# Attention stage: at a head border, VectorE's positive masks of the second quad come ahead of the old head's sums

**Profile.** How to read it: one execution, slowest core, us unless ns; L and a number is a source line. 1 busy time by engine, 2 the same in 40 slices (tenths; PEclk the granted TensorE clock), 3 DMA queues, 4 the chain that set the end, 5 groups by cost and what they waited for, 6 DMA issues and landing times. The chain is left out here.

```text
span 2256.0 us, 45404 instructions
## 1 busy us (share of the span) xinstructions
PE 2172.2 (96%) x17873; PEld 1438.5 (64%) x17873; DVE 1755.0 (78%) x3659; ACT 1034.5 (46%) x1362; POOL 293.0 (13%) x72
## 2 busy tenths in 40 slices
PE   8999999999999999999999999799997999999996
PEld 3544456444444444444666666588886999999996
DVE  8888885666666666667766676688887899999997
ACT  5443444000000000001556565334375999999995
POOL 0000000000000000000000000000000476665562
PEclk9999999999999999999999999899998999999998
DMA  9878882000000000101766666233351030221211
GB/s 341 274 238 281 252 266 93 29 10 11 19 10 10 19 10 21 36 0 36 215 206 211 207 209 210 74 91 102 92 183 53 20 96 30 75 78 45 82 38 39
DMA packets 206717, 243.17 MB, mean 108 GB/s; under 512 B 10602, under 2 KB 171692, under 8 KB 206508
## 3 DMA queue, kind: packets, MB, share of 16 engines
q1 hardware_dynamic: 206508, 240.46, 33.7%
HBM read 206.80 MB, written 33.62 MB: 107 GB/s over the span
## 5 line engine op out<-in xcount | busy, mean ns | idle before, releaser
L1093 DVE SCALAR_TENSOR_TENSOR acc<-ps,NN,acc 128x256 f32<-128x256 f32 x992 | 426.5, 479 | 194.3 <-PE ps L1127 167.4
L1967 PE MATMUL ps<-V,m_pos 128*128 128x130 f16 x4096 | 481.5, 219 | 24.0 <-DVE m_neg L1799 24.0
L1216 ACT ACTIVATE step<-s_bc,s_less 128x1024 int8<-128x1024 f32 x452 | 475.1, 1134 | 14.9 <-DVE m_neg L1799 13.4
L1969 PE MATMUL ps<-V,m_neg 128*128 128x130 f16 x4096 | 481.1, 221 | 0.0
L1967 PEld LDWEIGHTS ps<-V,m_pos 128*128 128x128 fp8e5 x4096 | 402.0, 98 | 32.9 <-DVE m_neg L1799 32.9
L1969 PEld LDWEIGHTS ps<-V,m_neg 128*128 128x128 fp8e5 x4096 | 392.6, 96 | 0.0
L1127 PE MATMUL ps<-w2hi,HT_hi 128*128 128x512 f16 x1024 | 388.1, 379 | 0.8 <-PEq L272 0.8
L1127 PE MATMUL ps<-w2hi,HT_lo 128*128 128x512 f16 x1024 | 388.1, 379 | 0.0
L1127 PE MATMUL ps<-w2lo,HT_hi 128*128 128x512 f16 x1024 | 388.1, 379 | 0.0
L1712 POOL TENSOR_SCALAR step<-s_bc,s_less 128x1024 int8<-128x1024 f32 x60 | 291.8, 4864 | 489.5 <-DVE m_neg L1799 489.5
L986 PE MATMUL ps<-S,hi 128*128 128x512 f16 x992 | 327.1, 381 | 5.2 <-DVE lo L822 5.2
(11 more groups left out here) (220 smaller groups left out, 2501.9 us busy)
## 6 DMA issues: line engine op xcount, KB each, us to landing
raw<-in_adj_t SPq DMA_DIRECT2D x256, 512.0 KB, 4.8
mask<-m SPq DMA_DIRECT2D x64, 256.0 KB, 5.4
raw<-mask SPq DMA_DIRECT2D x128, 128.0 KB, 2.1
M<-mask SPq DMA_DIRECT2D x32, 512.0 KB, 4.9
w2raw<-in_w SPq DMA_DIRECT2D x32, 256.0 KB, 2.8
xr<-x SPq DMA_DIRECT2D x32, 256.0 KB, 5.5
x<-xn SPq DMA_DIRECT2D x32, 256.0 KB, 4.8
s_bc<-s_rows SPq DMA_DIRECT2D x16, 512.0 KB, 4.0
```

The costliest lines, as they stand in the source:

```text
L1093: dve.scalar_tensor_tensor(acc[:, n], ps[:, n % 8, k * D:(k + 1) * D], weight, acc[:, n], ALU.mult, ALU.add).then_inc(chain, 1)
L1216: return act.activation(net.step[:, g % AHEAD, :, j], net.s_bc[:, h % 2].rearrange("p (r i) -> p r i", i=RB), ACT.Sign, bias=net.s_less[:, ...
L1967: pe.matmul(ps[:, t, 0:W2], m_pos[:, slot, t // 2, j, part].bitcast(F8), V[:, jt, h, 0].rearrange("p q f -> p (q f)"), start=go, stop=stop)
L1969: return pe.matmul(ps[:, t, W2:2 * W2], m_neg[:, slot, t // 2, j, part].bitcast(F8), V[:, jt, h, 1].rearrange("p q f -> p (q f)"), start=F ...
```

**Timings so far.**

| | before |
|---|---|
| median time | 2259.24 us |
| profiled execution, its own time | 2257.76 us |
| its span | 2256.0 us |
| PE busy, DVE busy, ACT busy, POOL busy | 2172.2, 1755.0, 1034.5, 293.0 us |
| PE busy in the window 1990 to 2021 us | 29.95 of 31.00 us |
| DVE idle ahead of the sums L1814, waiting for PE | 15.3 us in total, 27 times |
| shortest, median, longest GpSimd step L1712 (60 of them) | 3.697, 4.320, 11.743 us |

**Reference program.**

```python
def _L3_gnn_ref(x, adj, W, a):            # 4 heads of 64 features
    Wh = jnp.einsum('nd,hdo->nho', x, W)
    s_i = jnp.einsum('nho,ho->nh', Wh, a_src)
    s_j = jnp.einsum('nho,ho->nh', Wh, a_dst)
    e = jax.nn.leaky_relu(s_i[:, None, :] + s_j[None, :, :], NEG_SLOPE)
    e_masked = jnp.where(mask, e, -jnp.inf)      # mask: adj != 0, and the diagonal
    attention = jax.nn.softmax(e_masked, axis=1)
    h_prime = jnp.einsum('ijh,jho->iho', attention, Wh)
    return h_prime.reshape(n, h * fo)
x = _layernorm(x + _L3_gnn_ref(x, adj, L3_gnn_W, L3_gnn_a), axis=-1)
```

**Modification.** In the second quad (`k == 1`) of every head but the first, `leave` of the head before is called between the positive masks and the negative mask. Before, it was called after both masks of the first quad.

```diff
@@ masks(n, b, h, k) @@
                 last.then_inc(pos_ready, 1)
+                if k == 1 and n:
+                    leave(n - 1)
                 dve.scalar_tensor_tensor(
                     words(m_neg[:, slot]), words(step[:, g % AHEAD]), net.full[:].bitcast(U32), words(M[:, k]),
                     ALU.bitwise_xor, ALU.bitwise_and).then_inc(neg_ready, 1)
@@ the loop over heads and quads @@
                         before = heads[n - 1]
-                        if k == 0:
-                            leave(n - 1)
                         if k == 1:
                             factor(n - 1, *before)
```

**Estimate beforehand.** The prediction took VectorE's work as the bound, its idle time as the saving: 9.4 us gained at later borders and the first, about 6 us lost at three first-block borders, net -3.5 us, giving 2255.8 us, range 2250 to 2262.

**After the run.** About level: a run takes 0.32% less time than it did.

The changed kernel takes 2251.47 us (median of 9 runs, 2250.50 to 2254.38) against 2259.42 us (9 runs, 2257.58 to 2260.30): ratio 0.9968, 95% interval 0.9958 to 0.9978, faster by 7.95 us. The profiled execution took 2250.9 us, its span is 2249.1 us (before 2257.76 and 2256.0).

What follows compares the result with a forecast made beforehand.

Steps and rivals of the forecast that it cites:

- The likeliest case, within 0.2%: Whole kernel: time within 0.2% of before, chance 0.5; faster by over 0.2% had 0.37, slower by over 0.2% 0.13.
- both terms of the sum: Whole kernel: 9.4 us saved from VectorE's idle time, about 6 us lost at three first-block borders; together -3.5 us.
- What the moved masks cost TensorE: At a border: first sum ends about 0.7 us after TensorE could begin the new head, without TensorE waiting later in it.
- The gain at the later borders: Eleven borders after heads 4 to 14: VectorE's idle time of 0.46 to 0.88 us each is saved, about 8.5 us.
- The price in the first block: Three borders after heads 1 to 3: VectorE waits about 3.6 us for GpSimd's step, lengthening heads; 5 to 7 us altogether.
- The rival of the prediction: Eleven later borders: positive masks collide with GpSimd, 0.8 us each, eating the gain; near 2264 us, no separate chance given.

**Why the prediction was right, and which step was mis-sized.**

The prediction was 2255.8 us with a range of 2250 to 2262; the kernel went from 2259.42 to 2251.47 us. The range holds the time and the direction is right. The likeliest case, within 0.2%, is not what came: the gain is 0.32% by the ratio, twice the 3.5 us forecast, because both terms of the sum were off in the same direction, the loss more than the gain.

**The main cause.** In the attention stage VectorE stood idle ahead of the old head's sums, 0.31 and 0.53 us at a typical border, waiting for TensorE's last matmuls, and TensorE in turn waited for VectorE's masks later in each head. With the positive masks of the second quad in that gap VectorE hardly idles any more in the heads behind the fifth border: 0.7 us in the ten heads from the fifth to the fifteenth border instead of 8.2, and these heads took 302.35 us instead of 311.44. That VectorE's throughput and not TensorE's start is the limit was tested by putting the sums behind both masks of the second quad: TensorE may then start each head 1.2 us later, and the kernel took 2250.37 us, not 18 us more. ScalarE is close behind: in those ten heads it is busy for 300.8 of 302.35 us (VectorE for 301.7). VectorE never waited for one of its steps there, and ScalarE waited for VectorE three times, 1.2 us in all; so VectorE sets the pace, but a further saving on VectorE alone would soon meet ScalarE.

**What the moved masks cost TensorE was about right.** The prediction let the first sum end 0.7 us after TensorE could have begun the new head, and said that nothing is lost by it. At the ten later borders TensorE waited 5.5 us in all for the sums, 0.55 us each, and the heads became shorter all the same.

**The gain at the later borders was taken about 1 us too small.** The prediction said that about 8.5 us come from the eleven borders after heads 4 to 14 (the idle times there add up to 8.3). It was 9.4 us: 9.1 in the ten heads above and 0.3 in the last head. In those ten heads the idle times that the timeline of the kernel before gives in brackets add up to only 7.5. Such an idle time is counted from the recorded end of the instruction before, but without a wait the next instruction starts about 0.08 us ahead of that end: in the changed kernel a negative mask begins at 1988.08 and lasts 1.27 us, to 1989.35, and the positive masks begin at 1989.28. At 17 waits that is 1.4 us, and 7.5 + 1.4 = 8.9.

**The price in the first block was taken too large; this is the term that was mis-sized.** The prediction said that GpSimd's step for the second quad stands still while VectorE's masks run back to back, and that VectorE would therefore wait 3.6 us for it at each of the three borders after heads 1 to 3: 5 to 7 us in all. The mechanism held, and so did its price where it struck: at the border after head 2 the step took 11.74 us, VectorE waited 3.60 us for it, and the head that ends there took 33.29 us from first sum to first sum instead of 31.01, 2.3 us more where 1.6 to 2.4 had been forecast. But the wait came once in full, once in part (0.36 us) and once not at all, and the three borders together cost 2.15 us: by so much the heads 1 to 4 became shorter in the trace of the kernel that has the sums put back at these three (by the medians of all runs that kernel gained 3.05 us). With the 0.6 us that the first border of all gained (0.9 forecast), the four heads 1 to 4 grew by 1.5 us (124.10 to 125.62) and not by about 5. That is 3.6 of the 4.4 us by which the whole was missed. That one of the three waits stayed away and one was a tenth of its size is luck as far as the prediction goes; it had no reason for it.

Waiting is also only part of the price. The positive masks of these four heads took 63.7 us instead of 59.6, since more of them met a running step; in the ten later heads they took 150.8 us, before 150.9. And the full wait reached TensorE: it stood still for 3.6 us until the first sum was done at the border after head 2, and its granted clock then fell, from 1.00 to 0.50 between 1841.7 and 1843.7 us, the lower of its two levels (1.2 instead of 2.4 GHz), and was 1.00 again from 1844.7 on. With two of the four masks ahead of the sums it fell behind both full waits (0.61 from 1808 to 1812 us and again from 1874 to 1878 us); in the kernels without a full wait it is 1.00 behind this border. What the slow stretch costs by itself no run shows.

Why the step got in earlier at the other two borders is open. At the border after head 3 it took 6.18 us, and at the border after head 1 9.28 us:

```profile
1857.41 6.18 POOL L1712 TENSOR_SCALAR step<-s_bc,s_less 128x1024 int8<-128x1024 f32 x1 [3.23 <-DVE m_neg L1801]
...
1793.29 9.28 POOL L1712 TENSOR_SCALAR step<-s_bc,s_less 128x1024 int8<-128x1024 f32 x1 [3.22 <-DVE m_neg L1801]
```

In VectorE's timeline the mask that takes 1.24 or 1.25 us instead of 0.47 shows about where it got in:

```profile
1858.75 1.27 DVE L1801 SCALAR_TENSOR_TENSOR m_neg<-step,full,M 128x1024 uint32<-128x1024 uint32 x1
1860.04 1.24 DVE L1795 SCALAR_TENSOR_TENSOR m_pos<-step,pat,M 128x256 uint32<-128x256 uint32 x1
...
1797.41 1.27 DVE L1801 SCALAR_TENSOR_TENSOR m_neg<-step,full,M 128x1024 uint32<-128x1024 uint32 x1
1798.61 0.47 DVE L1795 SCALAR_TENSOR_TENSOR m_pos<-step,pat,M 128x256 uint32<-128x256 uint32 x1
1799.00 1.25 DVE L1795 SCALAR_TENSOR_TENSOR m_pos<-step,pat,M 128x256 uint32<-128x256 uint32 x1
```

At 1860.04 the first mask is the long one. It began 1.29 us after the negative mask before it, 0.1 us later than the usual 1.20, so a short gap may have let the step in. At 1798.61 the masks began after the usual 1.20 us; the first has its 0.47 us and the second is the long one, so there the step got in between two masks without a gap.

That the first block loses and GpSimd is the reason is shown: with only these three borders put back, the kernel took 2248.42 us, 3.05 us less than changed; with the same step made by ScalarE 2246.28 us, 5.2 us less; with GpSimd's step kept and one 0.68 us operation of VectorE moved to where the step comes due, 2244.90 us, 6.6 us less.

**The rival of the prediction did not come.** It had the masks at the eleven later borders collide with GpSimd, 0.8 us each. At those borders the four masks ahead of the sums take 1.66 us, as before. GpSimd's step already under way stood still through them instead: it took 7.77 us there and 6.18 us before, and VectorE needs it only two quads later.

```profile
2048.38 6.18 POOL L1712 TENSOR_SCALAR step<-s_bc,s_less 128x1024 int8<-128x1024 f32 x1 [3.02 <-DVE m_neg L1799]
...
2046.63 7.77 POOL L1712 TENSOR_SCALAR step<-s_bc,s_less 128x1024 int8<-128x1024 f32 x1 [3.02 <-DVE m_neg L1801]
```

The first row is from the kernel before, the second from the changed one.

**How VectorE and GpSimd hold each other up.** A step waited through more than a dozen mask instructions, and a mask that met a running step lost 0.8 us (1.25 instead of 0.47), while the step is 3.70 us long undisturbed; the sums, which read PSUM, let the step run on. The Trainium skill, page "SBUF — State Buffer", states in the section "Who interferes with whom" that a VectorE instruction with two SBUF inputs contends with a GpSimd instruction that reads SBUF, and in the section "SBUF: two separate sides" that whichever of the two starts first has the shared port pair for its whole instruction. The trace agrees that the two contend: the masks have two such inputs (step and M), and the step reads SBUF. It does not agree on the extent: the step was held up for longer than one mask, and the mask for much less than the whole step.

**What stays open.** The changed kernel's runs reach from 2250.50 to 2254.38 us, and those with half of the masks ahead from 2253.07 to 2257.91, while the kernel with the residual moved stays within 0.55 us. One full wait for GpSimd more or less in an execution would be of that size (2.3 us at the one border that had it), but only one execution of each has a trace, so this is not shown. Which boundary between two VectorE instructions lets a step in was not isolated either: those between masks mostly did not, those behind the residual and the statistics did.

**What to carry to other kernels.**

Work that is due anyway belongs ahead of an operation that waits for another engine, as long as it does not wait for a third one: list everything that the moved work waits for, not only what it delays. Look for an engine whose instructions of one kind have very different lengths (3.70 to 11.74 us here); a step that is late but hidden by an idle time becomes a wait as soon as that idle time is used. And where GpSimd shares a phase with dense VectorE work, a small operation of VectorE at the moment when GpSimd's work comes due can be worth nearly as much as the change itself: here 6.6 us for moving 0.68 us of work, beside 7.95 us for the change.

**What the runs showed of the hardware.**

- A GpSimd `tensor_scalar` of 128x1024 took 3.70 us undisturbed and 11.74 us when it began among VectorE's masks: before the change at each of the three borders after heads 1 to 3, after it at 1824.12. Each time it ended 3.6 us after the masks stopped, about the length of an undisturbed one, so most of its busy time in the trace is standing still.
- The other way the harm is small: of four masks one took 1.25 to 1.33 us instead of 0.47, and the step 4.32 instead of 3.70. Here is the one in VectorE's timeline of the changed kernel, behind `factor`:

```profile
1994.35 0.69 DVE L1823 TENSOR_TENSOR u<-u,bq 128x520 f32<-128x520 f32 x1
...
1995.36 1.25 DVE L1795 SCALAR_TENSOR_TENSOR m_pos<-step,pat,M 128x256 uint32<-128x256 uint32 x1
```

- The negative masks, 1.27 us long, kept their length beside a running step, and so did the other three of the four positive masks (0.47 us), though all of them read the same two tensors.
- TensorE's granted clock was 0.50 (its lower level) from 1841.7 to 1843.7 us in the changed kernel, after TensorE had stood still for 3.6 us; it was 1.00 before and from 1844.7 us on.
